# Free PSUM banks for gate and up, forty zero products behind gate, twelve fewer at the start

**Profile.** How to read it: one execution, slowest core, us unless ns; L and a number is a source line. 1 busy time by engine, 2 the same in 40 slices (tenths; PEclk the granted TensorE clock), 3 DMA queues, 4 the chain that set the end, 5 groups by cost and what they waited for, 6 DMA issues and landing times.

```text
span 91.7 us, 1678 instructions; the slowest of 8 cores (91.0 to 91.7 us)
## 1 busy us (share of the span) xinstructions
PE 81.9 (89%) x563; PEld 59.0 (64%) x563; DVE 64.7 (71%) x157; ACT 54.9 (60%) x124; POOL 30.9 (34%) x27
## 2 busy tenths in 40 slices
PE   5999688999999999999999999999999899348940
PEld 5999466854484342882568889999788469118410
DVE  0002358799958788999989899876997738959331
ACT  0500287639867467577996975968835257767310
POOL 2000027000069202655093049985780061070000
PEclk9999999999999999999999999999999999985555
DMA  1879999999999999983000000000000000000000
GB/s 6 218 223 264 250 287 272 318 370 311 339 306 326 332 302 334 357 314 157 7 0 0 0 7 0 0 0 0 0 0 0 0 7 0 0 0 0 0 0 29
DMA packets 3894, 12.24 MB, mean 133 GB/s; under 512 B 688, under 2 KB 1328, under 8 KB 3632
## 3 DMA queue, kind: packets, MB, share of 16 engines
q1 hardware_dynamic: 3456, 11.83, 41.4%
q10 hardware_dynamic: 432, 0.33, 1.4%
HBM read 12.09 MB, written 0.07 MB: 133 GB/s over the span
## 4 chain that ended last, share of the span: by engine, by line
PE 70%; issue 14%; POOL 5%; ACT 4%; DVE 2%; POOLq 2%; ACTq 0%
PE ps L705 11%; PE ps L871 9%; PE ps L851 9%; PE ps L714 8%; POOL mx_s L325 4%; PE ps L803 4%; PE ps L795 4%; PE ps L721 4%; PE ps L729 3%; PE ps L956 2%; POOLq L101 2%; PE ps L774 2%; PE ps L754 2%; PE ps L812 2%; PE ps L825 2%
## 5 line engine op out<-in xcount | busy, mean ns | idle before, releaser
L325 POOL TENSOR_TENSOR mx_s<-mx_q,mx_blocks 128x1024 bf16<-128x1024 bf16 x6 | 11.5, 1912 | 17.2 <-DVE mx_q L651 17.2
L318 POOL TENSOR_TENSOR ffn<-ffn,mx_blocks 128x1024 f32<-128x1024 f32 x6 | 11.5, 1914 | 16.5 <-DVE mx_blocks L634 16.4
L429 ACT ACTIVATE probs<-ps,small 128x256 f32<-128x256 f32 x24 | 12.6, 566 | 5.2 <-PE ps L851 4.6
L871 PE MATMUL ps<-values,probs 128*128 128x129 f32 x96 | 13.1, 278 | 0.1
L871 PEld LDWEIGHTS ps<-values,probs 128*128 128x128 f32 x96 | 12.1, 191 | 1.6 <-ACT probs L429 0.7
L714 PE MATMUL ps<-warm 128*128 128x128 bf16 x118 | 9.7, 261 | 1.1 <-DVE warm L466 1.1
L714 PEld LDWEIGHTS ps<-warm 128*128 128x128 bf16 x118 | 9.4, 121 | 1.4 <-DVE warm L466 1.1
L639 DVE SCALAR_TENSOR_TENSOR ffn<-ps,ffn 128x512 f32<-128x512 f32 x12 | 8.1, 676 | 2.1 <-ACT ps L458 2.1
L851 PE MATMUL ps<-wk_ctx,k_ctx_t 128*128 128x256 f32 x32 | 8.7, 386 | 0.0
L647 DVE SCALAR_TENSOR_TENSOR mx_q<-ps,ffn 128x512 bf16<-128x512 f32 x12 | 8.2, 680 | 0.2
L458 ACT ACTIVATE ps<-ffn 128x512 f32<-128x512 bf16 x12 | 7.2, 601 | 1.6 <-DVE mx_q L647 1.5
(11 more groups left out here) (154 smaller groups left out, 161.6 us busy)
## 6 DMA issues: line engine op xcount, KB each, us to landing
ffn<-in_ffn SPq DMA_DIRECT2D x6, 512.0 KB, 18.3
wq<-in_wq SPq DMA_DIRECT2D x1, 2048.0 KB, 20.3
wo<-in_wo SPq DMA_DIRECT2D x1, 2048.0 KB, 27.1
ctx_t<-in_ctx_t SPq DMA_DIRECT2D x1, 512.0 KB, 9.1
wk_ctx<-in_wk_ctx SPq DMA_DIRECT2D x1, 512.0 KB, 10.1
wv_ctx<-in_wv_ctx SPq DMA_DIRECT2D x1, 512.0 KB, 11.6
wk<-in_wk SPq DMA_DIRECT2D x1, 512.0 KB, 21.8
wv<-in_wv SPq DMA_DIRECT2D x1, 512.0 KB, 23.8
```

The source lines that it names most:

```text
L318: pool.tensor_tensor(by_block(ffn[:, i]), by_block(ffn[:, i]), per_block(mx_blocks[:, 1, i]), ALU.mult)\
L325: pool.tensor_tensor(by_block(mx_s[:, i % 2]), by_block(mx_q[:, i % 2]), per_block(mx_blocks[:, 2, i]), ALU.mult)\
L429: act.activation(probs[:, i], ps[:, SBANKS[i % 3], 0:GW], ACT.Exp, bias=other_bias if kt == KT - 1 else shift, scale=k_rms[:, kt * NKV + g ...
L871: last = pe.matmul(ps[:, o_bank(g, r), r * VW:(r + 1) * VW], probs[:, i, r * P:(r + 1) * P], values[:, kt, g], start=(i % KT == 0 and r == ...
```

**Timings so far.**

- median of 3 runs: 94.64 us (94.37 to 94.66)
- the profiled execution: 94.6 us, span 91.7 us on core 4, the slowest
- spans of the 8 cores: 91.0 to 91.7 us
- TensorE busy: 81.9 us (89%)
- first feature product starts, core 4: 7.96 us
- w_ot is issued: 4.29 us
- products that need w_ot (L738) start: 15.29 us
- xq_t copied (L441): 79.09 to 79.36 us
- ScalarE copies down chunk 0 (L438), then silu (L444) starts: 79.25 us for 1.02 us, then 81.12 us
- the residual's ten products: 83.75 to 85.24 us
- down products (L956): 85.82 to 88.12 us
- last layer norm: 88.14 to 89.76 us
- granted clock, core 4: 1.00 to about 82 us, 0.50 from there

**Task.**

```python
x = _layernorm(x + _L0_attn_ref(x, W_q, W_kv, W_o))              # Fourier features, normalised, cumulative sum, back
x = _layernorm(x + _L0_xattn_ref(x, ctx, wq, wk, wv, wo, ...))   # 16 heads, 4 kv heads, 768 keys
# _L0_ffn_ref
gate = einsum(q_act(x), q_w(w_gate))          # both quantised in blocks of 32 with a shared exponent
up   = einsum(q_act(x), q_w(w_up))            # 256 -> 1024
inter = silu(gate) * up
x = _layernorm(x + einsum(q_act(inter), q_w(w_down)))            # 1024 -> 256
```

**Modification.** Gate goes to bank 6 as before, up to bank 2 in place of bank 7, so gate no longer waits for the last rounding of the weights; it waits in its place for the last copy out of bank 2. A new job of 40 zero products into bank 3 stands behind gate and up on TensorE. The first job of zero products has 20 and not 32; with the 42 of the second, 62 stand in front of the features.

```diff
-WARM, WARM_BANK = (32, 44, 42), (7, 2, 2)
+GATE_BANK, UP_BANK = 6, 2
+
+WARM, WARM_BANK = (20, 44, 42, 40), (7, 2, 2, 3)
...
-    ("heads", 4), ("warm", 1), ("down_turn", 0), ("xq", 0), ("gate", 0), ("down_turn", 1), ("residual", 0), ("iq", 0), ("iq", 1), ("iq", 2),
+    ("heads", 4), ("warm", 1), ("down_turn", 0), ("xq", 0), ("gate", 0), ("warm", 3), ("down_turn", 1), ("residual", 0), ("iq", 0), ("iq", 1), ("iq", 2),
...
-                    act.activation(gate, ps[:, 6], ACT.Silu).then_inc(S["silu_done"], 1)
+                    act.activation(gate, ps[:, GATE_BANK], ACT.Silu).then_inc(S["silu_done"], 1)
...
-                    step(dve.tensor_tensor(gate, gate, ps[:, 7], ALU.mult), "gate_step")
+                    step(dve.tensor_tensor(gate, gate, ps[:, UP_BANK], ALU.mult), "gate_step")
...
                     pe.wait_ge(S["mx_turned"], 4)
-                    pe.wait_ge(S["mx_rounded"], 2 * CHUNKS)
+
                     pe.wait_ge(S["o_done"], NKV + 1)
+                    pe.wait_ge(S["o_t_out"], NKV + 1)
...
-                                last = pe.matmul(ps[half * QB:(half + 1) * QB, 6 + m], xq_t[:, k], w_t[:, 2 * m + k, half * W:(half + 1) * W],
+                                last = pe.matmul(ps[half * QB:(half + 1) * QB, (GATE_BANK, UP_BANK)[m]], xq_t[:, k], w_t[:, 2 * m + k, half * W:(half + 1) * W],
```

**Predicted.** TensorE was taken as the bound from the w_ot products on. The end's 2.0 us plus the front's 0.3 us gave 2.3 us, so 94.64 becomes 92.3 us, between 91.6 and 93.4 us; faster 0.92.

**Effect.** Run time went down by 3.0%.

The changed kernel takes 92.05 us (median of 4 runs, 91.73 to 93.39) against 94.65 us for the kernel before beside it; the ratio of the two is 0.970, with a 95% interval of 0.962 to 0.978. The profiled execution took 92.18 us, with a span of 90.0 us on core 2, the slowest. The largest span fell by 1.7 us and the profiled execution by 2.4 us; what lies outside the span shrank from 2.9 to 2.2 us, and no view of the profile says why.

What follows compares the result with a forecast made beforehand.

Steps and rivals of the forecast that it cites:

- Free banks alone win little: At the end, gate starts near 79.4 us and silu about 0.8 us earlier, but the down turns wait for GpSimd until 82.80 us.
- The zero products hold the clock: Before the down turns, forty products fill the gap to near 82.85 us, clock stays full, turns take 0.61 not 1.01 us.
- The size of the end: From the down turns on, full clock was to save 2.0 us: 1.0 us before the first down product, 1.0 us in them.
- the 1.0 us expected before the first down product: ScalarE's copy ends near 84.5 us, so the first down product starts near 84.8 us and not at 85.82 us.
- the 1.0 us expected from the down products: Down products, 2.3 us at half clock, take about 1.3 us, paced by ScalarE's copies.
- The size of the front: At the start, twelve fewer zero products end the features about 0.63 us earlier; 0.1 to 0.6 us counted, 0.3 us taken.
- the discount for w_ot: At the front, w_ot lands at 15.19 us and its products began at 15.29 us, so not all of 0.63 us lasts.
- The slower side: Clock still falls at 82 us, some eleven of forty products delay the rest 0.4 us; 95.0 us total; slower given 0.04.

**Why the prediction was nearly right in its sum, and where its terms were off.**

**The main cause.** The kernel lost 2.6 us (94.65 to 92.05 us; by the ratio of 0.970 it is 2.8 us), and most of it is the end, where TensorE now keeps its full clock of 2.4 GHz because products on zeros fill the time in which it waited. From the turn of the last but one head tile to the last layer norm (the end stretch) every core takes 14.29 us, where six of eight took 16.09 us: 1.80 us. Before, TensorE was busy for 0.53 and 0.52 us of the two microseconds from 80 us on, its granted clock fell to 0.50 at 82 us, and the turns, the residual and the down products all ran at half rate. With 40 zero products in the gap the turns take 0.61 and not 1.01 us, and the down part 1.39 and not 2.32 us. That the clock is the cause, and not something else in the edit, is shown by cores that ran the same instructions at their end: in one execution of the kernel with only the twelve products at the start removed, the end stretch was 14.97 and 14.96 us on two cores whose clock stayed up, and 16.10 us on a core beside them whose clock fell.

**Free banks alone win little: right.** The prediction said that an earlier gate is off the path, as the turns wait for GpSimd. With the banks changed alone the kernel took 94.70 us beside 94.85 us, no measurable difference, and the same 16.09 us at the end on six cores. Gate did start 1.07 us sooner, and TensorE only waited longer behind it.

**The zero products hold the clock: right, and they need the banks.** With 22 zero products behind gate and the old banks the kernel took 93.72 us: the clock held on five cores and fell on three, with the wait ahead of gate left in place. Where it held, the end took 14.97 us; the last 0.68 us to 14.29 us come from the earlier gate, since TensorE there no longer waits 0.83 us for VectorE. So the parts do not add: the banks are worth nothing with the clock down and 0.68 us with it up. With both parts the clock held on every core of seven executions.

**The size of the end: over-estimated, 2.0 us against 1.80 us.** Of the 1.0 us expected before the first down product, 0.87 us came (85.02 us, against 85.82 us plus the 0.07 us by which that core arrived later). The prediction let ScalarE's copy of down chunk 1 alone set that point, as if the quantised values were already there; that copy did end at 84.54 us, but the turn of the first quantised piece started at 84.43 us, released by VectorE, and its copy could start only at 84.70 us. Of the 1.0 us expected from the down products, 0.93 us came.

**The size of the front: under-estimated, 0.3 us against 0.5 to 0.7 us.** The term that was mis-sized is the discount for w_ot. Its landing was read on one core, where it came 0.1 us before it was needed, and was taken to hold the slowest core back in general. With the twelve zero products removed alone the kernel took 94.17 us beside 94.85 us, 0.7 us less (0.4 to 1.0), of which 0.56 us lie in the mean span of the slowest core. The landing of w_ot varies: issued at 4.29 us on core 4 before, it took 8.5 to 10.9 us over the eight cores before and 8.6 to 10.5 us after. In the kernel before, the core whose features start last was the slowest; after, such a core had its full 0.74 us at the product with w_ot, while a wait for it (0.70 us) fell on a core that had started 1.4 us sooner. The size of 0.63 us for twelve products at the faster rate was sound, and the discount was too large. It was not nothing: over the eight cores the middle start of that product moved by 0.53 of the 0.63 us. Nor does TensorE bound every core from there on, as the prediction had it: after the change two cores lost 1.0 and 0.65 us behind that product, one waiting 0.7 us for the load of wv, the other 0.58 us for ScalarE's copy of the values, and the first of them was the slowest of its execution. Why these waits fall on one core and not on another is not shown.

**A part that the sum did not have.** The prediction took the whole gain from inside the span. With the end changed and all 74 zero products kept at the start, the mean span of the slowest core fell by 1.8 us, the end stretch's share, and what lies outside it by 0.4 us more (2.8 to 2.4 us). What shortened that part stays open. So the sum came near in part by luck: the end gave 0.2 us less than forecast, and the front and the time outside the span gave more.

**The slower side did not occur.** It was that the clock falls at 82 us although TensorE is kept busy, so that some of the forty products run at half rate and push everything behind them back by 0.4 us. With both gaps closed it was at 1.00 on all eight cores up to 86 us; where it fell later, the end stretch was still 14.29 us. A form of it did occur with 22 zero products and the old banks: where the clock fell on a core, they took 2.53 us in place of 1.40 us and delayed the turns. By these 0.05 us for each product its price was too small: at 60 ns each from 80.45 us on, fourteen and not eleven are left at 82 us, which makes about 0.7 us.

The Trainium skill, "TensorE: Matmul & The Clock Gate", in the section "What's actually happening", says that the gate's measured settings are 4 or 8 pulses of every 8, with nothing between. The traces here agree: the granted clock is 0.50 or 1.00, and the values between (0.56, 0.76) are stretches in which it changed. By that rule a stretch keeps the whole clock or half of it, so a filling that leaves one wait open can succeed on one core and fail on the next. The 22 zero products with the old banks did just that, with 14.97 us where the clock held and 15.57 us where it fell.

**What to carry to other kernels.**

Where TensorE has gaps ahead of a last chain of small products, look at the granted clock behind the gaps, and on every core. Filling them with products that write a bank nobody reads, ending just when the awaited data come, can be worth more than shortening the work: here starting gate 1.07 us sooner gave nothing by itself. Close all gaps of the stretch together. With one left the clock still fell on three of eight cores here, and the fillers then took 1.8 times as long and stood in the way. For the start of a kernel, do not take one core's landing time of a load as the limit: read the load's landing and the wait for it on all cores.

**What was not expected of the hardware.**

At the start the profile grants TensorE a clock of 1.00 from the first microsecond, yet the zero products pass at 12 to 13 per microsecond until 4 to 7 us, depending on the core, and only then at 21. Twelve per microsecond is also what they did late in a kernel at a granted clock of 0.50. TensorE by stretch on core 4 before, around the moment of the change:

```profile
6.00:7.00 1.00, 1.00 (x13) 1.00 0.80 215
7.00:8.10 1.10, 1.10 (x21) 1.00 1.09 323
```

So there the count tells the rate, and that column does not. The moment differs from core to core and from run to run: with the same 74 zero products the features start between 6.97 and 7.96 us in the execution before, and between 6.49 and 7.96 us in one of the kernel with only the end changed. The Trainium skill, in the same page and section, says that the number of products at the low rate at a kernel's start varies between runs of the same kernel; the spread of these starts agrees. With 62 zero products the starts lie between 5.84 and 7.22 us.

The clock can come back within the same chain of work. With 22 zero products behind gate and the old banks it was down on core 0 from 81 us to about 84.5 us, with TensorE busy all the while, and at 1.00 again for the down products.
